# Edge slots packed by node tile with a mixed zone, in a four-layer graph network

### Which function is being tuned?

```python
# layer 0: scaled messages, summed by SOURCE node
messages = x[dst] * fsum                       # fsum: one scalar per edge
agg = segment_sum(messages, src, num_segments=n)
# layers 1 (run twice) and 3: attention, softmax over the edges into dst (3: 8 heads)
logit = leaky_relu(a_src[src] + a_dst[dst])
out = segment_sum(h[src] * softmax_over_dst(logit), dst, num_segments=n)
# layer 2: a small network on each edge, mean over dst
hidden = relu(node_part[src] + edge_attr_64 @ Wm_edge)
out = segment_sum(hidden @ Wm2, dst, num_segments=n) / max(degree, 1)
```

### What was edited?

A node tile no longer begins at a new slot tile. Each node tile's full groups of 128 edges (by a running total) go to regular slot tiles, 733 of them, each of one node tile; what is left goes, packed, to a zone of 49 tiles whose rows belong to several node tiles. A zone tile is then multiplied once for every node tile that it meets: 97 such meetings ("incidences") at most, in 13 halves, whose node tile and zone tile are found on chip. A pass has 92 regular halves and 13 zone halves where it had 104 halves, and 733 + 49 = 782 indirect DMAs where it had 829. Setup's slot rounds get a step that moves edges past a node tile's full groups into the zone (12 counted steps become 16), the 30 MB fill of the edge records shrinks to two halves, and the edge network's pass keeps X in DRAM while the zone's rows use its place. The layer 0 sum by source is as it was.

```diff
-MAX_TILES = (E + NODE_TILES * (P - 1)) // P
-NT = -(-MAX_TILES // (2 * G)) * 2 * G
+REG = -(-(E - NODE_TILES * (P - 1)) // P)      # 733
+REG_HALVES = -(-REG // G)                      # 92
+ZONE_AT = REG_HALVES * G
+ZT = -(-(E - REG * P) // P)                    # 49
+ZH = -(-ZT // G)                               # 7
+INC = NODE_TILES + ZT - 1                      # 97
+IH = -(-INC // G)                              # 13
+NT = ZONE_AT + ZH * G
...
 # setup, fill of the records
-sp.dma_start(rec_d[0:SLOTS, :].rearrange("(k p j) w -> p k (j w)", p=P, j=G),
-             pad_rec[:, :].unsqueeze(1).to_broadcast([P, NT // G, G * RW])).then_inc(filled, 16)
+for k in (REG_HALVES - 1, NT // G - 1):
+    sp.dma_start(rec_halves[k], pad_rec[:, :]).then_inc(filled, 16)
...
 # setup, one slot round on VectorE; every step runs for two node tiles (h)
+def carry_and_find_zone(h, eq, cum, b):
+    carry_on(h, eq, cum, b)
+    v.tensor_scalar(to_zone[h][:, 0:n], cum[:, 0, :], zone_from[0:EP, b], zone_shift[0:EP, b],
+                    ALU.is_ge, ALU.mult).then_inc(count, 1)
+def move_to_zone(h, eq, cum, b):
+    v.tensor_tensor(cum[:, 0, :], cum[:, 0, :], to_zone[h][:, 0:n], ALU.add).then_inc(count, 1)
...
 step(2, equal_to)
 step(6, running_count)
-step(8, carry_on)
-step(10, mask)
-step(12, gather_slots)
+step(10, carry_and_find_zone)
+step(12, move_to_zone)
+step(14, mask)
+step(16, gather_slots)
...
 # message pass: VectorE
+order = Order(("zone", 5, 5, IH))              # a zone half after every fifth regular one
+def prepare_zone(k, m):
+    ...
+    at = zone_tiles(mybir.EngineType.DVE, m)
+    oh_free(k)
+    for j in range(G):
+        nc.vector.tensor_tensor(zone_local[:, j:j + 1], zone_flat[:, bass.ds(at[j] * (RW - EA), 1)],
+                                first_node[:, t + j:t + j + 1], ALU.subtract).then_inc(zone_located, 1)
+    dve.wait_ge(zone_located, m * G + G)
+    onehot(k % 2, zone_local.unsqueeze(2)).then_inc(oh_ready, 1)
+def finish_zone(k, m):
+    ...
+    dve.wait_ge(pe_done, k + 2)
+    for j in range(incidences_in(m)):
+        if m or j:
+            dve.wait_ge(zone_added, m * G + j)
+        acc = acc_flat[:, bass.ds(at[j] * AW, D)]
+        nc.vector.tensor_tensor(acc, acc, bank[2 + j // 4][:, j % 4 * P:j % 4 * P + P], ALU.add) \
+            .then_inc(zone_added, 1)
...
 # message pass: GpSimd, after the regular half zone_sent_after
+for j in range(ZT):
+    pool.indirect_dma_start(msg_d, bass.IndirectOffsetOnAxis(ap=zone_pos[:, j:j + 1], axis=0),
+                            acc_rows[:, j, 0:MW], None).then_inc(zone_sent, 16)
...
 # gather passes: GpSimd, once, after half 3 (attention) or 9 (edge network)
+def gather_zone(pool, zone_rows, table, w, free, signals, zone_in):
+    pool.wait_ge(free, signals)
+    for j in range(ZT):
+        pool.indirect_dma_start(zone_rows[:, j, 0:w], None, table,
+                                bass.IndirectOffsetOnAxis(ap=zone_ix[:, j:j + 1], axis=0)).then_inc(zone_in, 16)
...
 # gather passes: TensorE sums a zone half
+def sum_zone(self, pe, m, onehots, messages, stride):
+    k = self.order.place["zone", m]
+    at = zone_tiles(mybir.EngineType.PE, m)
+    self.wait_for_psum(pe, k)
+    for j in range(incidences_in(m)):
+        ins = nc.tensor.matmul(self.places.at(k, j, self.w), tiles_of_half(onehots)[:, j, :],
+                               messages[:, bass.ds(at[j] * stride, self.w)], start=True, stop=True)
+    return ins
...
 # order of the halves: attention, then edge network
+order = Order(("pick", 2, 1, IH), ("weights", weighed_after, 1, 1 if heads > 1 else 0), ("zone", 22, 5, IH))
...
+edges = Order(("zone", 14, 2, ZH))
+order = Order(("zone", 30, 4, IH))
```

More of the change, by code:

```diff
@@ L79, in tiles_in, with zone_tiles_in, incidences_in, __init__ @@
 def tiles_in(n):
-    return G if n < 2 * ITERS - 1 else LAST_TILES
+    return min(G, REG - n * G)
+def zone_tiles_in(u):
+    return min(G, ZT - u * G)
+def incidences_in(m):
+    return min(G, INC - m * G)
+class Order:
+    def __init__(self, *extras):
+        self.halves, self.after = [], {}
+        for kind, first, every, count in extras:
+            for i in range(count):
+                self.after.setdefault(first + i * every, []).append((kind, i))
+        for n in range(REG_HALVES):
+            self.halves.append(("regular", n))
+            self.halves.extend(self.after_half(n))
+        assert len(self.halves) == REG_HALVES + sum(count for kind, first, every, count in extras)
+        self.place = {half: k for k, half in enumerate(self.halves)}
+    def after_half(self, n):
+        return self.after.get(n, [])
 class Steps:
@@ L279, in setup @@
             cums_psum = [bank[2 + h][:, 0:2 * CH].rearrange("p (q c) -> p q c", q=2) for h in range(2)]
+            to_zone_psum = [bank[2 + h][:, 2 * CH:3 * CH] for h in range(2)]
             unread = bank[1][:, 0:CH]
@@ L286, in setup @@
             ntile_i = [tb([P, NB2], I32) for q in range(2)]
-            upto = [tb([P, NB2]) for q in range(2)]
-            upto_col = [tb([64, 1]) for q in range(2)]
+            upto = [tb([P, NB2]) for q in range(3)]
+            upto_col = [tb([64, 1]) for q in range(3)]
+            edges_upto, before_zone = tb([P, NB2]), tb([P, NB2 + 1])
+            zone_from, zone_shift = tb([P, NB2]), tb([P, NB2])
+            place_in_zone = tb([1, IH * G])
             offs = tb([P, 2, NB2])
@@ L710, in _ @@
                         dve.wait_ge(offs_in_psum, 2)
[L711 to L720, removed]
@@ L723, in slot_round @@
+                        st.then(v.scalar_tensor_tensor(off[0], before_zone[:, 0:NB2], -1.0, bank[0][:, 0:NB2], ALU.add, ALU.add))
+                        st.then(v.tensor_tensor(off[1], ntile[1], bank[1][:, 0:NB2], ALU.add))
+                        st.then(v.tensor_tensor(zone_shift, zone_shift, before_zone[:, 0:NB2], ALU.subtract))
+                        st.then(v.scalar_tensor_tensor(zone_shift, zone_shift, float(ZONE_AT * P), zone_from, ALU.add, ALU.subtract))
                         def slot_round(i, c, count, base, helped):
@@ L729, in slot_round @@
                             running = cums if helped else cums_psum
+                            to_zone = to_zone_psum if helped else [cums[h][:, 0, :] for h in range(2)]
                             def step(done, work):
@@ L1267, in gnn @@
         pk = sb("pk", [P, G, 16])
+        zone_oh = sb("zone_oh", [P, G * P])
+        zone_ohT = [sb(f"zone_ohT{q}", [P, G * P], BF16) for q in range(2)]
+        zone_pk = sb("zone_pk", [P, ZT * 16])
+        zone_ix = src_ix[:, ZONE_AT:ZONE_AT + ZT]
         poolt, spt = sem("pool_tick"), sem("sync_tick")
@@ L1293, in node_tiles, with zone_tiles @@
                 skip_runtime_bounds_check_because="setup cuts them at NODE_TILES - 1")[1]
+        def zone_tiles(engine, m):
+            return nc.values_load_multi_w_load_instructions(
+                tile_of_i[0:1, bass.ds(m * G, G)], engines=[engine], min_val=0, max_val=ZT - 1,
+                skip_runtime_bounds_check_because="setup cuts them at ZT - 1")[1]
         def known(n, least):
@@ L1339, in layer0_dst_pass @@
         def layer0_dst_pass():
+            order = Order(("zone", 5, 5, IH))
+            zone_sent_after = order.halves[order.place["zone", IH - 1] + 7][1]
             rec_in, scaled, sent, kept, oh_out, turned_out = (
@@ L1363, in body @@
[L1363 to L1372, removed]
-                            elif not first:
-                                keep_onehots(i - 1, 1)
@@ L1375, in _ @@
-                    looped(sp, ITERS, body)
-                    keep_onehots(ITERS - 1, 1)
+                        sp.dma_start(turned_d[stored(half)], ohbT[h]).then_inc(turned_out[h], 16)
+                    load(0)
+                    for k, half in enumerate(order.halves):
+                        if half[0] == "regular" and half[1] + 1 < REG_HALVES:
+                            load(half[1] + 1)
+                        if k == 2:
+                            for u in range(ZH):
+                                sp.dma_start(zone_fields[:, u * G:u * G + G, :],
+                                             rec_v[REG_HALVES + u].rearrange("p (j w) -> p j w", j=G)[:, :, EA:RW]) \
+                                    .then_inc(zone_in, 16)
+                        if k:
+                            keep_onehots(k - 1, order.halves[k - 1])
@@ L1422, in _ @@
                     dve.wait_ge(cleared, 4)
-                    prepare(0, 0)
-                    def body(i, last):
-                        for h in range(2):
-                            nh, step = ahead(h)
-                            if not (last and h == 1):
-                                prepare(i + step, nh)
-                            finish(i, h)
-                    body(0, False)
-                    for i in range(1, ITERS - 1):
-                        body(i, False)
-                    body(ITERS - 1, True)
@@ L1454, in turn, with pick @@
                         return ins
```

(117 more changed lines are left out.)

559 lines of the change are left out of this document (373 added, 186 removed).

### What does the profiler show before the change?

The page is one execution under the profiler, slowest core; times in us unless marked ns, Lnnn a source line. Parts: engine busy times, 40 slices in busy tenths (PEclk is TensorE's granted clock), DMA queues, the critical chain, the costliest instruction groups (busy, mean ns, idle before and its releaser), DMA issues. The chain is left out here.

```text
span 7068.0 us, 68586 instructions
## 1 busy us (share of the span) xinstructions
PE 3256.1 (46%) x17163; PEld 2911.8 (41%) x17163; DVE 3155.8 (45%) x9781; ACT 1631.3 (23%) x4111; POOL 4964.7 (70%) x5221
## 2 busy tenths in 40 slices
PE   5000001455454954444444444445777775444444
PEld 2000001444444944444434444434666664444443
DVE  8999511223223653333353333345333336544445
ACT  7000001122112842222232222223222223000000
POOL 3777776777777727777747777765777774777776
PEclk8555555666666975556565665656777777656665
DMA  6333333444444824444424444433444442444444
GB/s 240 102 116 116 116 116 105 161 158 159 159 161 162 286 75 133 130 133 134 134 84 138 134 134 130 133 102 114 135 134 136 135 137 66 132 137 134 135 137 115
DMA packets 508195, 953.46 MB, mean 135 GB/s; under 512 B 203737, under 2 KB 238896, under 8 KB 507811
## 3 DMA queue, kind: packets, MB, share of 16 engines
q1 hardware_dynamic: 350150, 642.35, 26.7%
q0 software_dynamic: 157664, 306.73, 16.7%
HBM read 674.23 MB, written 274.45 MB: 134 GB/s over the span
## 5 line engine op out<-in xcount | busy, mean ns | idle before, releaser
L1653 POOL DMA_INDIRECT edge_buf<-node_table,ixr x1664 | 1574.0, 946 | 542.7 <-issue 506.6
L1653 POOL DMA_INDIRECT Y<-node_table,ixr x1652 | 1560.5, 945 | 503.3 <-issue 502.7
L1333 DVE TENSOR_TENSOR ACC<-ACC,bank 128x129 f32 (+2 forms) x3316 | 966.9, 292 | 538.9 <-issue 132.9
L1504 POOL DMA_INDIRECT layer_messages<-edge_buf,ixr x829 | 794.9, 959 | 290.8 <-issue 262.6
L1816 PE MATMUL bank<-adc,turned_buf 128*128 x2487 | 339.4, 195 | 1417.8 <-DVE z L1769 852.9
L496 POOL DMA_INDIRECT edge_records<-edge_buf x782 | 753.3, 963 | 256.8 <-issue 236.6
L1816 PEld LDWEIGHTS bank<-adc,turned_buf 128*128 128x128 bf16 x2487 | 255.7, 103 | 1554.7 <-issue 1502.4
L1317 PE MATMUL bank<-Y 128*128 128x129 f32 (+2 forms) x3304 | 748.0, 416 | 158.0 <-ACT Y L1802 102.9
L1317 PE MATMUL bank<-edge_buf,Y 128*128 128x129 f32 (+2 forms) x3328 | 752.3, 415 | 134.2 <-ACT edge_buf L1802 106.8
L1317 PEld LDWEIGHTS bank<-Y 128*128 128x128 f32 x3304 | 699.1, 318 | 180.6 <-issue 171.8
L1317 PEld LDWEIGHTS bank<-edge_buf,Y 128*128 128x128 f32 x3328 | 703.4, 318 | 156.1 <-issue 155.4
(11 more groups left out here) (322 smaller groups left out, 5218.4 us busy)
## 6 DMA issues: line engine op xcount, KB each, us to landing
Y<-onehots SPq DMA_DIRECT2D x416, 512.0 KB
turned_buf<-onehots_turned SPq DMA_DIRECT2D x312, 256.0 KB
edge_buf<-edge_records SPq DMA_DIRECT2D x208, 288.0 KB, 3.1
layer_messages<-ACC SPq DMA_DIRECT2D x28, 2112.0 KB
onehots<-Y SPq DMA_DIRECT2D x104, 512.0 KB, 2.9
XI<-layer_messages SPq DMA_DIRECT2D x84, 528.0 KB, 4.7
edge_records<-H SPq DMA_DIRECT2D x1, 29952.0 KB, 79.6
onehots_turned<-turned_buf SPq DMA_DIRECT2D x104, 256.0 KB
```

The lines of the kernel that those rows point to most:

```text
L1333: nc.vector.tensor_tensor(acc, acc, places.at(q, j, w), ALU.add).then_inc(added, 1)
L1504: pool.indirect_dma_start(msg_d, bass.IndirectOffsetOnAxis(ap=ixr[h][:, j:j + 1], axis=0), rows[h][:, j, 0:MW], None).then_inc(sent[h], 16)
L1653: pool.indirect_dma_start(ring[q][:, j, 0:w], None, table, bass.IndirectOffsetOnAxis(ap=ixr[q][:, j:j + 1], axis=0)).then_inc(rows_in[q], 16)
```

### What were the times without the change?

| | before |
|---|---|
| median of 3 runs | 7069.46 us |
| span of the profiled execution | 7068.0 us |
| GpSimd (POOL) busy | 4964.7 us (70%) |
| TensorE (PE) busy | 3256.1 us (46%) |
| VectorE (DVE) busy | 3155.8 us (45%) |
| ScalarE (ACT) busy | 1631.3 us (23%) |

### Faster or slower?

The changed kernel takes 6838.57 us (median of 4 runs, 6837.34 to 6839.32) where the kernel before takes 7067.70 us beside it. The profiled execution spans 6837.6 us.

The account below looks back on a forecast made before the run. The prediction took GpSimd's indirect DMAs to bound every pass the change touches. From 7069 us, less 297, plus 35, 28 and 27, it forecast 6862 us, range 6,785 to 6,945.

Parts of the forecast that it names:

- The removal: Message scatter and four gather passes: 47 fewer indirect DMAs in each of five passes, 1.26 us each, take off about 297 us.
- The message pass: Message pass: 13 zone halves add turns; six turns take about 53.5 us against GpSimd's 50.5, adding 35 us.
- The first slot chunk: Setup: four more VectorE operations a round, about 0.28 us each, in 25 rounds before the first record scatter, add 28 us.
- The later chunks: Setup's record scatter: at about 30 us more a chunk, early short chunks no longer keep ahead; stalls add 27 us.
- The fill off the path: Setup: the dropped 30 MB fill was not on the path, so no time was counted for it.
- The other side of the forecast: All five passes: chains between engines set the pace, 105 halves at 10 us, kernel about 7,175 us; slower given chance 0.04.

### Why was the prediction right?

**The main cause.** The kernel became 229 us faster (7067.7 to 6838.6 us, ratio 0.9674, interval 0.9663 to 0.9686) because GpSimd issues 782 indirect DMAs a pass where it issued 829, each at about 1.25 us, in five passes, four of which nothing else holds up. Each of those four, the gather passes, fell by 59.2 to 59.9 us, and 47 x 1.25 is 58.8. The kernel before with 47 gathers a pass left out and its 104 halves kept took 6835.1 us, 233 us less, with passes as long as those of the changed kernel; and the changed kernel with seven eighths of the zone's matmuls and adds left out of these passes took 6841.9 us, no less than the 6838.6 us with them. So the number of halves and the added zone work count for nothing there. The Trainium skill's page "DMA: Bandwidth & Descriptors", section "SWDGE vs HWDGE vs iDMA", says that for DMAs issued from GpSimd software on that engine computes the descriptors; the trace agrees, in that every indirect DMA keeps GpSimd busy, for 0.944 to 0.963 us. The bytes make no visible difference: 0.963 us for a scatter of 128 rows of 288 bytes, 0.958 us for one of 528 bytes a row.

**The removal: 297 us forecast in five passes of 47 DMAs less.** It was right in size (47 x 5 x 1.26 is 296). Four passes gave 237.6 us by the timeline. In the fifth, the message pass, 43.0 us came, and with its stalls taken away it fell by a further 13.9 us (1015.2 to 1001.3 us), 57 in all.

**The message pass: 35 us of stalls forecast, some 16 came** (59.2 us for 47 DMAs at the 1.26 us of this pass, less the 43.0 gained). That a zone half's turn would stall GpSimd was right; the size was not, and the way it was reckoned does not hold. The forecast took 8.7 us for one turn of VectorE and TensorE between two halves, from a turn that had begun with waiting for a free row buffer: its 1601.0 us is the small copy into that buffer, and the scaling itself began at 1601.38. When TensorE is late, the small copies move ahead, and in the changed kernel's timeline a regular turn that nothing delays takes 7.5 us (1519.39 to 1526.86). The forecast also reckoned a rate: five turns of 8.7 us and one of 9.5 for the zone, about 53.5 us (they add up to 53.0), against 50.5 us of DMAs. With the measured turns such a sum gives no stall at all: of five steps from one regular half to the next, one takes 17.7 us over the zone half and four take 7.5, which is 47.7 us. So that the term came within a factor of about two is in part luck.

The stall is one of latency. A zone half puts 17.7 us between the scalings of two regular halves, and with two row buffers GpSimd then waits 0.9 to 2.5 us, behind 12 of the 13 zone halves, 14.8 us in all above the 0.3 us that are usual between two DMAs. With a zone half after every sixth regular one, not every fifth, the pass was only 2.5 us shorter. With one add in place of eight it was 13.8 us shorter, and with the eight adds kept but moved to where VectorE waits anyway, 13.9 us.

**The first slot chunk: 28 us forecast, 19.4 came.** Mis-sized too. Setup finds the slots in rounds, 25 for each chunk of columns, and the first chunk's rounds stand ahead of the first record scatter. The estimate for four added operations a round, 0.28 us each, was 1.1 us; a round became 0.79 us longer. These are one round each of VectorE's timeline, in the kernel before and in the changed one, in the first chunk, with the first row of the next round:

```profile
153.57 0.66 DVE L741 TENSOR_SCALAR Y<-Y,iota_row 128x168 bf16<-128x168 bf16 x2
154.27 1.25 DVE L745 TENSOR_TENSOR_SCAN Y<-Y,H 128x84 f32<-128x84 bf16 x4
155.55 0.24 DVE L750 TENSOR_SCALAR H<-Y 128x2 f32<-128x2 f32 x2
155.83 0.54 DVE L753 TENSOR_TENSOR Y<-Y 128x84 f32<-128x84 f32 x2
156.40 0.70 DVE L756 TENSOR_TENSOR Y<-Y 128x84 f32<-128x84 f32 x2
157.20 0.66 DVE L741 TENSOR_SCALAR Y<-Y,iota_row 128x168 bf16<-128x168 bf16 x2
```

```profile
154.13 0.44 DVE L794 TENSOR_SCALAR Y<-Y,iota_row 128x168 bf16<-128x168 bf16 x2
154.60 1.25 DVE L798 TENSOR_TENSOR_SCAN Y<-Y,H 128x84 f32<-128x84 bf16 x4
155.88 0.17 DVE L803 TENSOR_SCALAR H<-Y 128x2 f32<-128x2 f32 x1
155.96 0.36 DVE L808 TENSOR_SCALAR bank<-Y,H 128x84 f32<-128x84 f32 x1
156.23 0.26 DVE L803 TENSOR_SCALAR H<-Y 128x2 f32<-128x2 f32 x1
156.40 0.36 DVE L808 TENSOR_SCALAR bank<-Y,H 128x84 f32<-128x84 f32 x1
156.79 0.40 DVE L813 TENSOR_TENSOR Y<-Y,bank 128x84 f32<-128x84 f32 x2
157.22 0.57 DVE L816 TENSOR_TENSOR Y<-Y 128x84 f32<-128x84 f32 x2
157.82 0.61 DVE L819 TENSOR_TENSOR Y<-Y 128x84 f32<-128x84 f32 x2
158.53 0.44 DVE L794 TENSOR_SCALAR Y<-Y,iota_row 128x168 bf16<-128x168 bf16 x2
```

From one round's start to the next's pass 3.6 us in the first and 4.4 us in the second. The new zone test added 0.63 us to the step that carries on, and the move 0.43 us: 1.06 us, as estimated. But the step of the two equality tests became 0.23 us shorter (they take 0.44 us in place of 0.66) and that of the last add 0.09 us. In the kernel before, an operation of GpSimd's (0.40 us, at 153.78) ran beside the equality tests; in the changed kernel its counterpart falls elsewhere:

```profile
153.78 0.40 POOL L476 TENSOR_TENSOR Y<-ident,H 128x128 f32<-128x128 f32 x1
```

```profile
153.25 0.40 POOL L516 TENSOR_TENSOR Y<-ident,H 128x128 f32<-128x128 f32 x1
```

In the first of the 25 rounds of the kernel before no operation of GpSimd's ran beside these tests, and there they took 0.44 us too; in each of the other 24 one did, and the second test ended 0.06 us after it:

```profile
74.13 0.44 DVE L741 TENSOR_SCALAR Y<-Y,iota_row 128x168 bf16<-128x168 bf16 x2
```

That VectorE's operation was held up by GpSimd's is an inference from these rounds; it was not tried by itself. The Trainium skill's page "SBUF — State Buffer", section "SBUF: two separate sides", says that the two engines share one pair of ports as an exclusive lock, which a VectorE operation meets in a two-port mode or with two SBUF inputs. The second test, 0.38 us long beside GpSimd's operation and 0.26 us without, agrees with that; the first, which had begun 0.2 us before it, also took 0.31 us in place of 0.26, and no run shows whether these tests run in such a mode.

**The later chunks: 27 us of stalls forecast, 29.1 came** (the record scatter took 1029.3 us in place of 1000.2), in the way forecast: at about 30 us more a chunk (23 to 31 came) the early, short chunks no longer keep ahead. From one chunk's first round to the next chunk's, the second chunk (84 columns) went from 90.9 to 113.9 us on VectorE and the third (112 columns) from 102.6 to 129.3, both now longer than GpSimd's 106 us for a chunk of 84; so the scatter stood still for 8.0 us behind the first chunk and 22.0 us behind the second. The two slot steps alone, in the kernel before, cost 50.8 us and gave nearly the same start (193.7 us) and the same waits. Seven chunks of 112, each scattered in 143 us, took the stalls away and put 14.6 us on the first chunk: 6826.9 us.

**The fill off the path.** Right: with the whole 30 MB fill of the edge records put back the changed kernel took 6841.3 us, 2.7 us more, and the record scatter began within 0.3 us of where it had.

**The sum.** Setup cost 48.5 us where 55 were forecast, the message pass's stalls 16 where 35 were. Both errors lie on the same side, hence 6838.6 us where 6862 us was forecast. The other side of the forecast, that chains between engines would set all five passes, did not come: inside the gather passes GpSimd waits for another engine for 1.2 us at most.

### What carries over to other kernels?

Where one engine issues DMAs back to back and waits for nothing, count its DMAs; work that other engines gain or lose counted for nothing here as long as their turn stayed within the buffers. In the double-buffered stage an inserted long turn stalled the DMAs nearly each time it came, also where the rate left room, so reckon such a turn as a latency against the buffers in reserve; here moving its adds to where VectorE waits anyway, with two PSUM banks of their own, won 13.3 us. When a producer that works in chunks gets slower, reckon each chunk against the consumption of the one before it: with even chunks and the late adds together the kernel took 6815.0 us where the changed kernel took 6841.6 us on the same chip.

### What was not expected of the hardware?

GpSimd's scatters pause by some 1.5 us more than usual after every 112 DMAs, 143 us apart, in the record scatter and in the message scatter alike (1.80 and 1.86 us between two DMAs where 0.30 us is usual, 13 times in the kernel before); the gathers show no such pause in 829. No wait in the profile goes with it, and its cause stays open. It makes about 20 us of the two scatter stages of the kernel before. In the message pass of the changed kernel three of the six pauses were longer (2.2 to 3.7 us), and the last came after 185 DMAs, so neither the length nor the distance is fixed.
